# Attention over 128 heads: the head of TensorE's loop moves to the first slot of an instruction fetch block

### What does this kernel compute?

```python
q = (x @ Wq.T).reshape(d, n, h)          # d = 128 heads, n = 3327, h = 8
k = (x @ Wk.T).reshape(d, n, h)
v = (x @ Wv.T).reshape(d, n, h)
a = jnp.einsum('dnh,dmh->dnm', q, k) * scale
a = a + spatial_encoding + edge_encoding  # both are adj
a = jax.nn.softmax(a, axis=2)
out = jnp.einsum('dnm,dmh->dnh', a, v)
return out.reshape(n, h * d) @ Wo.T
```

### What was edited?

The loop gets one more argument, which places the loop's first instruction on TensorE at slot 0 of a block of instruction fetch. The body's instructions and all semaphores stay as they are.

```diff
                 for n in range(SCORE_LEAD):
                     scores(0, n)
-                with nc.Fori(0, BLOCKS * BODIES - 1, engines=(mybir.EngineType.PE,), hint_back_edge=True) as i:
+                with nc.Fori(0, BLOCKS * BODIES - 1, engines=(mybir.EngineType.PE,), hint_back_edge=True,
+                             head_slot={mybir.EngineType.PE: 0}) as i:
                     body(i, True)
                 body(BLOCKS * BODIES - 1, False)
```

### What did one profiled run look like?

One profiled execution on the slowest core, in us unless ns is written; L12 is line 12 of the kernel. 1 busy time (PEld: TensorE's weight loads), 2 busy tenths in 40 slices (PEclk: granted clock), 3 DMA queues, 4 the chain that ended last, 5 costly groups with the idle time before them and its releaser, 6 DMA issues. The chain is left out here.

```text
span 11445.2 us, 545249 instructions
## 1 busy us (share of the span) xinstructions
PE 10747.6 (94%) x216535; PEld 6833.4 (60%) x216535; DVE 10355.4 (90%) x10893; ACT 10428.5 (91%) x9224; POOL 6440.7 (56%) x3236
## 2 busy tenths in 40 slices
PE   8759999999999999999999999999999999999998
PEld 6526666666665666666666666666666666666666
DVE  7679999999998999999998999999999999999997
ACT  3359999999999999999999999999999999999996
POOL 4345555555555555555555555555555555555554
PEclk9889999999999999999999999999999999999999
DMA  6571111111112111111112111111112111111112
GB/s 223 176 249 40 40 40 40 40 40 40 39 41 76 40 40 40 40 40 40 40 40 77 40 40 40 39 40 39 40 40 79 40 40 40 40 40 40 39 40 80
DMA packets 572920, 651.18 MB, mean 57 GB/s; under 512 B 172173, under 2 KB 511251, under 8 KB 566867
## 3 DMA queue, kind: packets, MB, share of 16 engines
q1 hardware_dynamic: 570130, 617.66, 19.4%
q0 software_dynamic: 832, 1.71, 0.0%
HBM read 485.17 MB, written 133.77 MB: 54 GB/s over the span
## 5 line engine op out<-in xcount | busy, mean ns | idle before, releaser
L1074 DVE SCALAR_TENSOR_TENSOR at_double<-attention_adj_t,at_score 128x832 f32<-128x832 f32 x10240 | 9685.7, 1016 | 832.5 <-PE at_score L1019 827.0
L999 POOL TENSOR_TENSOR at_single<-at_single,attention_adj_t 128x832 f32<-128x832 f32 x3072 | 6104.4, 1987 | 4422.1 <-ACT at_single L1088 4390.9
L1091 ACT ACTIVATE at_double<-at_double 128x1664 f32<-128x1664 f32 x5120 | 8097.9, 1632 | 63.7 <-DVE at_double L1074 55.4
L1019 PE MATMUL at_score<-at_q,at_k 128*32 128x512 bf16 (+1 forms) x106496 | 7397.2, 349 | 233.8 <-ACT at_double L1091 171.2
L1035 PE MATMUL at_acc<-at_double,at_v 128*9 128x208 f32 x81920 | 5546.9, 339 | 221.6 <-issue 220.8
L1019 PEld LDWEIGHTS at_score<-at_q,at_k 128*32 128x32 bf16 x106496 | 3668.4, 145 | 2662.5 <-DVE at_double L1074 1152.0
L1088 ACT ACTIVATE at_single<-at_score 128x832 f32<-128x832 f32 x3072 | 2757.6, 898 | 394.2 <-PE at_score L1019 394.2
L1035 PEld LDWEIGHTS at_acc<-at_double,at_v 128*9 128x9 f32 x81920 | 2165.7, 91 | 1244.2 <-issue 278.4
L1035 PE MATMUL at_acc<-at_single,at_v 128*9 128x208 f32 x24576 | 1650.9, 339 | 0.0
L1035 PEld LDWEIGHTS at_acc<-at_single,at_v 128*9 128x9 f32 x24576 | 655.7, 91 | 282.0 <-issue 0.7
L287 POOL TENSOR_TENSOR layer_col_acc<-layer_col_acc,st_a_rows 128x3328 f32<-128x3328 f32 x26 | 189.2, 7278 | 181.0 <-DMA st_a_rows<-in_adj_dram 181.0
(11 more groups left out here) (123 smaller groups left out, 1251.8 us busy)
## 6 DMA issues: line engine op xcount, KB each, us to landing
at_k<-k_parts_scratch SPq DMA_DIRECT2D x1536, 156.0 KB
at_q<-q_parts_scratch SPq DMA_DIRECT2D x4608, 13.0 KB
at_v<-v_scratch SPq DMA_DIRECT2D x512, 112.5 KB
adj_t_scratch<-st_a_t SPq DMA_DIRECT2D x26, 1664.0 KB, 7.6
st_a_rows<-in_adj_dram SPq DMA_DIRECT2D x25, 1663.5 KB, 8.7
attention_adj_t<-adj_t_scratch SPq DMA_DIRECT2D x16, 2080.0 KB, 16.6
attended_scratch<-at_o SPq DMA_DIRECT2D x1920, 7.3 KB
q_parts_scratch<-pr_partsq SPq DMA_DIRECT2D x39, 512.0 KB, 4.6
```

What stands on the lines that cost most here:

```text
L999: pool.tensor_tensor(slot(n), slot(n), at[:, plan.chunk[n], :], ALU.mult).then_inc(multiplied, 1)
L1019: last = pe.matmul(score[plan.buffer(n)][32 * t:32 * (t + 1), a:b], keys[:, 32 * t:32 * (t + 1)], q[k][:, a:b], start=True, stop=True, til ...
L1074: dve.scalar_tensor_tensor(out=slot(n), in0=at[:, plan.chunk[n], :], scalar=2.0, in1=score[plan.buffer(n)][:, 0:NB], op0=ALU.mult, op1=ALU ...
L1091: act.activation(doubles[buffer][:], doubles[buffer][:], ACT.Exp).then_inc(exped, 1)
```

### How fast was the old version?

| what | value |
|---|---|
| time, median of 3 runs | 11439.6 us (11436.19 to 11452.0) |
| the profiled execution: its own time, its span | 11446.91 us, 11445.2 us |
| TensorE matmul, busy | 10747.6 us, 94% |
| VectorE, busy | 10355.4 us, 90% |
| ScalarE, busy | 10428.5 us, 91% |
| GpSimd, busy | 6440.7 us, 56% |
| busy between 7000 and 8000 us: TensorE, VectorE, ScalarE | 962.79, 924.29, 961.02 us |
| TensorE's granted clock, mean | 0.99 of full |

### Faster or slower?

The kernel now needs 3.8% less time.

The kernel takes 11010.33 us after the change (median of 4 runs, 11005.36 to 11014.46) against 11439.35 us beside it: a ratio of 0.9622, 95% interval 0.9608 to 0.9637. That is 429.0 us less, or 3.40 us for each of the 126 back edges.

The account below looks back on a forecast made before the run. With all three engines nearly full in attention, the prediction had ScalarE waiting on TensorE's scores about once per pass. It took 11439.6 - 220.8 = 11218.8 us, put a few us back for partly covered passes: 11225 us, range 11130 to 11340.

Parts of the forecast that it names:

- TensorE's stop inside the second value step: At the back edge, after six of eight matmuls: waiting for the next code block, 220.8 us over 126 times, expected hidden.
- ScalarE would pass the gain on: In the attention loop, ScalarE's idle 3.0 us per pass exceeds the 1.75 us issue wait, so nearly all is passed on.
- the sentence that left the gap of 1.13 us at the head in: TensorE's late first score of a new pass, 171.2 us over 124 times, was left in the predicted time.
- A knock-on from one wait to the other, the rival reading: At the back edge, only the issue wait is for code; the late head start is ScalarE's lag; no chance given.
- The way to a slower kernel that the forecast named: Jump just behind a block's start: each of 126 edges waits 2.7 instead of 1.75 us, about 11560 us; slower 0.08.

### Why the time fell by twice what was forecast

The main cause: TensorE waited for code twice at each of the loop's 126 back edges, and the new position hides both waits. Code comes in blocks of 256 slots, one instruction to a slot (192 + 64 and 232 + 24, below). Placing the same loop at slot 192 gave the old time (11450.0 against 11446.5 us) and both waits back; at slot 48 it gave the new one (11017.7 us). So neither the first slot nor the placing as such does it, but how many instructions lie between a block's boundary and the jump, on both sides of it. The two waits were worth 220.8 + 171.2 = 392.0 us of TensorE's time, and the kernel became 429.0 us faster; TensorE's busy time fell as well, by 60.0 us (10747.6 to 10687.6).

The step that TensorE's stop inside the second value step is the end of the head's block was right. With the head at slot 192 the stop lay 64 instructions behind the head, with slot 232 it lay 24 behind, and both sums with the slot are 256; the old kernel's 65 put its head at slot 191. At slot 0 its 220.8 us became 2.8 us.

The step that ScalarE would pass the gain on was right as well. Its waits for scores fell from 394.2 to 34.2 us and those for VectorE's sums from 55.4 to 20.8 us; these 394.6 us are most of the 432.4 us by which the recorded span became shorter, and 38.6 us more are in its busy time (10428.5 to 10389.9 us).

The step that failed is the sentence that left the gap of 1.13 us at the head in. The profile put that gap down to an exponential of ScalarE, 171.2 us over 124 times, and the forecast took it for something that the change doesn't touch. It was the head's own block, not there yet at the jump. The old pass ended 113 slots into its last block; the new one ends 178 slots in, and that is long enough, with the hint on the back edge, for the block to arrive. The instruction queue agrees: in the traces the packet taken for the head's block started 1.11 us ahead of the pass's last value matmul before, and 2.68 us ahead of it after the change (medians). Three runs show it. With the head at slot 96, which leaves 18 slots in the last block and 160 behind the head, the stop in the value step was gone and the wait at the head was 3.1 us. With slot 232 (154 slots in the last block, 24 behind the head) it was the other way round: no wait at the head and 2.2 us at the block's end. With slot 0 and without the hint the wait at the head came back, 3.0 us, and the kernel took 11471.6 us. A knock-on from one wait to the other, the rival reading, would have made slot 96 about as fast as the change (11010 to 11060 us), and it took 11538.8 us. The size of the forecast follows from this: 220.8 us were counted, and 171.2 us more were in the same two lines of the waits.

The way to a slower kernel that the forecast named, a jump just behind a block's start for about 11560 us, is real: slot 96 is that case, at 11538.8 us. That the times are close is in part luck: the forecast had one wait growing from 1.75 to 2.7 us, and what was measured is a wait of 3.1 us at the head in place of two of 1.4 and 1.75 us, with a lower granted clock behind it (0.976 over the run, against 0.99 before). The forecast could have counted the pass: 3506 instructions from slot 191 on end at slot 113 of a fifteenth block, so the change, at slot 0, had to do away with one block in each pass, and the instruction queue moved 1800 packets instead of 1926.

The traces also show where a block's end costs something. The instruction queue's 31.56 MB in 1926 packets of the kernel before are 16.4 KB each, and a pass has 15 of them, but the 126 issue waits of its value steps all stood at the first crossing behind the jump, 1.75 us each. At the crossings further into a pass none recurred: the attention's matmuls had 5 more issue waits in the whole span, 13.9 us in all. Without the hint the wait at the head was 3.0 us in the mean of 123 waits; with the hint and 178 slots in the last block 3 waits were left, 10.9 us in all.

### What carries over to other kernels?

In a loop of many blocks of code, look at the first crossing of a block behind the jump and at the stretch between the last crossing and the jump: here each had to last as long as a fetch, about 3 to 4 us (estimated from the waits at the head and the time that the slots before them take; in the traces 2.7 to 3.0 us of it lie between the start of the head's packet and the head's first score, in the median of each kernel that waited there), and the loop's length modulo 256 (178, of 3506) decided whether one position could give both. A wait that recurs once per pass at the loop's head may be code even where the profile names another engine, as it did here for 171.2 us; moving the head by some slots tells. With this position the room in the last block is about 3.7 us (estimated: 178 slots at 34 in 0.70 us), so a longer or shorter body wants the slot to be chosen anew. There is hardly any to spare at slot 0: the head's packet starts 2.96 us ahead of the head's first score. At slot 48, with 226 slots in the last block, it starts 4.44 us ahead and the time was the same (11017.7 against 11010.3 us), so slot 48 leaves more room at that end.

### What was not expected of the hardware?

A single long wait cost more than its length here. With the head at slot 96, the windows around one back edge, where the first score waited 3.24 us and began at 1157.98 us (the column before the last two is the granted clock):

```profile
1152.00:1156.00 4.00, 2.74 (x64) 1.68 (x56) 3.62 (x4) 3.94 (x5) 3.64 (x2) 1.00 0.11 21
1156.00:1160.00 4.00, 2.02 (x24) 1.00 (x28) 0.95 (x1) 1.64 (x2) 0.30 (x1) 0.61 0.51 129
1160.00:1164.00 4.00, 4.00 (x60) 1.89 (x52) 1.88 (x3) 2.19 (x2) 1.25 (x1) 0.54 0.20 45
1164.00:1168.00 4.00, 4.00 (x96) 2.58 (x92) 3.95 (x5) 2.83 (x4) 0.97 (x2) 1.00 0.03 6
```

Behind the wait of 3.24 us, in which TensorE stood idle, the granted clock read 0.61 and then 0.54, and a group of eight matmuls took 0.91 us instead of 0.53; from 1164 us on it read 1.00 again. The traces' records of the clock hold two values, 0.5 and 1.0, and here 0.5 was granted from 1156.85 us for 6.83 us. The lower clock doesn't follow every long wait: in the same kernel the windows from 1072 to 1084 us, around a wait of 3.39 us, read 1.00. Between 1000 and 11400 us 0.5 was granted in 81 stretches, 372 us in all, with slot 96, and in 6 stretches, 51 us, in the kernel before. Over whole runs the mean granted clock was 0.976 with slot 96, 0.981 with slot 232 and 0.979 without the hint, against 0.99 in the kernel before, where the same lost time was cut into two shorter waits. That is the likely reason why slot 96 is slower than the kernel before, with nearly the same wait in total (380.6 against 392.0 us): TensorE's busy time is 71.2 us longer (10818.8 against 10747.6) of the 92.3 us by which the span is. The clock by itself wasn't tried.
